# First attention of a two-layer kernel: weights and first input loaded, split and multiplied in parts along the contraction, codes loaded last

**Profiler page.** One profiled execution on the slowest core, in us unless ns is written; L12 is line 12 of the kernel. 1 busy time (PEld: TensorE's weight loads), 2 busy tenths in 40 slices (PEclk: granted clock), 3 DMA queues, 4 the chain that ended last, 5 costly groups with the idle time before them and its releaser, 6 DMA issues.

```text
span 959.4 us, 13459 instructions
## 1 busy us (share of the span) xinstructions
PE 867.2 (90%) x5382; PEld 727.2 (76%) x5382; DVE 678.8 (71%) x814; ACT 357.6 (37%) x673; POOL 12.4 (1%) x15
## 2 busy tenths in 40 slices
PE   2879999999869999999989999999995799896997
PEld 2769888988757888788867888888784344685996
DVE  5698979979847997888876887444443574775764
ACT  5366565666453312121221212222221010674553
POOL 1100000000000000000000000000001000000000
PEclk9999999999969999999998999999997799897999
DMA  7002112020316001010000101005526603521000
GB/s 271 23 6 73 45 40 62 23 78 2 130 63 258 17 16 33 1 33 16 16 17 17 52 0 56 1 0 234 183 109 234 248 1 152 242 89 44 1 0 22
DMA packets 23760, 69.77 MB, mean 73 GB/s; under 512 B 2848, under 2 KB 11424, under 8 KB 21152
## 3 DMA queue, kind: packets, MB, share of 16 engines
q1 hardware_dynamic: 23232, 67.52, 19.2%
q0 software_dynamic: 480, 1.57, 0.4%
HBM read 55.98 MB, written 13.11 MB: 72 GB/s over the span
## 4 chain that ended last, share of the span: by engine, by line
PE 83%; DVE 7%; ACT 5%; DMA 3%; issue 2%; POOL 0%; SPq 0%; DVEq 0%; ACTq 0%
PE PS L701 24%; PE PS L719 11%; PE PS L564 10%; PE PS L829 6%; PE PS L914 5%; PE PS L585 5%; PE PS L633 4%; PE PS L767 4%; PE PS L926 2%; PE PS L877 2%; PE PS L608 1%; PE PS L599 1%; PE PS L620 1%; DMA h_dram<-h_tile 1%; ACT kbd L976 1%
## 5 line engine op out<-in xcount | busy, mean ns | idle before, releaser
L701 PE MATMUL PS<-ys,wtabA 128*128 (+1 forms) x576 | 136.5, 393 | 6.9 <-DVE wtabA L1335 5.1
L701 PEld LDWEIGHTS PS<-ys,wtabA 128*128 128x128 f32 x576 | 109.2, 190 | 30.7 <-issue 7.0
L564 PE MATMUL PS<-xs,w_sb 128*128 128x256 f32 x768 | 99.8, 292 | 36.1 <-DVE xs L1347 17.0
L564 PEld LDWEIGHTS PS<-xs,w_sb 128*128 128x128 f32 x768 | 97.4, 200 | 38.0 <-issue 20.8
L1081 ACT ACTIVATE sg<-PS 128x512 f32<-128x512 f32 x44 | 26.3, 599 | 212.7 <-PE PS L701 212.7
L701 PE MATMUL PS<-ys,wtabB 128*128 (+1 forms) x384 | 89.7, 389 | 0.0
L701 PEld LDWEIGHTS PS<-ys,wtabB 128*128 128x128 f32 x384 | 72.1, 188 | 15.0
L1463 DVE TENSOR_TENSOR hf<-sg,PS 128x512 f32<-128x512 f32 x44 | 30.3, 690 | 62.3 <-ACT sg L1081 34.7
L719 PE MATMUL PS<-hs,wtabA 128*128 128x512 f32 x288 | 69.2, 389 | 0.0
L719 PEld LDWEIGHTS PS<-hs,wtabA 128*128 128x128 f32 x288 | 54.1, 188 | 11.2
L976 ACT COPY kbd<-PS 32x256 f32<-32x256 f32 x128 | 46.5, 363 | 34.2 <-PE PS L564 32.7
(11 more groups left out here) (204 smaller groups left out, 1430.8 us busy)
## 6 DMA issues: line engine op xcount, KB each, us to landing
idx_raw<-in_idx SPq DMA_DIRECT2D x22, 384.0 KB, 3.2
w_raw<-in_w SPq DMA_DIRECT2D x5, 1024.0 KB, 5.9
xr<-in_xT SPq DMA_DIRECT2D x8, 512.0 KB, 4.0
y_dram<-yc SPq DMA_DIRECT2D x8, 512.0 KB, 3.7
y_raw<-y_dram SPq DMA_DIRECT2D x4, 1024.0 KB, 8.3
x<-in_xT SPq DMA_DIRECT2D x1, 4096.0 KB, 16.0
wq_sb<-in_wq SPq DMA_DIRECT2D x2, 2048.0 KB, 7.5
h_dram<-h_tile SPq DMA_DIRECT2D x16, 256.0 KB, 2.0
```

The source lines that it names most:

```text
L564: mm = nc.tensor.matmul(out, w_sb[w][a][:, k, e * P:(e + 1) * P], xs[b][:, k, :], start=(n == 0), stop=(n == 3 * KD - 1))
L701: mm = nc.tensor.matmul(PS[:, 4 + 2 * p + q, :], w[a][:, q * D + k * P:q * D + (k + 1) * P], ys[b][:, k, bass.ds(c * CF, CF)], start=(n == ...
```

**Starting point.**

| what | before |
|---|---|
| time, median of 3 runs | 963.88 us (963.56 to 963.98) |
| the profiled execution: its own time, its span | 961.26 us, 959.4 us |
| TensorE matmul busy | 867.2 us (90%) |
| VectorE busy | 678.8 us (71%) |
| ScalarE busy | 357.6 us (37%) |
| chain that ended last | PE 83%, DVE 7%, ACT 5%, DMA 3%, issue 2% |
| mean granted TensorE clock | 0.964 of full speed |
| VectorE table unit "entry" (L1252), x55 | mean 1088 ns |

**Reference program.**

```python
# first layer, attention (Wq, Wk, Wv, Wo: 512 x 512; x: 32 x 64 x 512; 16 heads of 32)
q, k, v = proj(x, Wq), proj(x, Wk), proj(x, Wv)
beta = jnp.minimum(attention_precision, 4.0)[:, None]
scores = jnp.einsum('bhqd,bhkd->bhqk', q * beta, k) / np.sqrt(HEAD_DIM)
attn = jax.nn.softmax(jnp.where(causal, scores, lowest), axis=-1)
y = jnp.einsum('bsd,ed->bse', merged_heads(attn @ v), Wo)
# first layer, feed-forward: weights are codes 0..15 into a table of 16 numbers
gate, up = einsum(y, lut[gate_idx]), einsum(y, lut[up_idx])
x = x + einsum(silu(gate) * up, lut[down_idx])
# second layer: adapters, router, top-k attention and a dense feed-forward (not touched here)
...
```

**Change tried.** The loads of the four weights become nine parts (keys: four slices of the contraction; queries and values: two halves; output: whole), the first chunk of x two halves, in the order in which they are issued; the constants and the codes' first loads stand behind them. ScalarE and VectorE split part by part. The first keys and queries are multiplied slice by slice of the contraction in the outer loop (the output tiles in the inner one), each slice after the wait for its parts. Of the first block's 19 table units VectorE does 4 before the first turn, behind the split of x for chunk 1, and 15 in turn 0. ScalarE converts the second half of the codes after the queries' copies, and splits x for chunk 1 before it copies the values.

```diff
--- before.py
+++ after.py
@@ -258,7 +258,12 @@
         ident_made = sem("ident_made")
         zeroed = sem("zeroed")
         beta_ready = sem("beta_ready")
-        w_in = [sem(f"w_in{n}") for n in range(4)]
+        PARTS = [(1, 0, 1), (1, 1, 2), (1, 2, 3), (1, 3, 4), (0, 0, 2), (0, 2, 4), (2, 0, 2), (2, 2, 4), (3, 0, 4)]
+        NPARTS = len(PARTS)
+        w_in = [sem(f"w_in{n}") for n in range(NPARTS)]
+        x_first_in = [sem(f"x_first_in{n}") for n in range(2)]
+        x_first_hi = sem("x_first_hi")
+        x_first_lo = sem("x_first_lo")
         w_hi = sem("w_hi")
         w_lo = sem("w_lo")
         x_in = sem("x_in")
@@ -394,8 +399,8 @@
         CODES_READ = 16
         IN_TURNS = GROUPS[0][1] + 1
         BLOCK_STEPS = 5
-        UNITS_FIRST = 10
-        UNITS_TURN = [9] + [10, 9] * (IN_TURNS - 1) + [0]
+        UNITS_FIRST = 4
+        UNITS_TURN = [15] + [10, 9] * (IN_TURNS - 1) + [0]
         UNITS_STEP = [4, 4, 4, 4, 3] * (NBLK - IN_TURNS) + [0] * (NSTEP - BLOCK_STEPS * (NBLK - IN_TURNS))
         turn_unit = [UNITS_FIRST + sum(UNITS_TURN[:i]) for i in range(NCA + 1)]
         step_unit = [turn_unit[NCA] + sum(UNITS_STEP[:s]) for s in range(NSTEP + 1)]
@@ -417,23 +422,36 @@
                 sp.dma_start(idx_raw[:, :], idx[h]).then_inc(idx_in, 16)
 
             def load_x(c):
-                sp.wait_ge(x_hi, c)
-                sp.wait_ge(x_lo, c)
+                if c == 1:
+                    sp.wait_ge(x_first_hi, 2)
+                    sp.wait_ge(x_first_lo, 2)
+                else:
+                    sp.wait_ge(x_hi, c - 1)
+                    sp.wait_ge(x_lo, c - 1)
                 sp.dma_start(xr[:, :, :], xT[:, :, c * CA:(c + 1) * CA]).then_inc(x_in, 16)
 
             def store_y(c):
                 sp.wait_ge(y_copied, 2 * c + 2)
                 sp.dma_start(y_dram[:, :, c * CA:(c + 1) * CA], yc[:, :, :]).then_inc(y_stored, 16)
 
+            def load_w(m):
+                n, k0, k1 = PARTS[m]
+                sp.dma_start(w_raw[n][:, k0:k1, :], w0[n][:, k0:k1, :]).then_inc(w_in[m], 16)
+
+            def load_first_x(n):
+                sp.dma_start(xr[:, 2 * n:2 * n + 2, :], xT[:, 2 * n:2 * n + 2, 0:CA]).then_inc(x_first_in[n], 16)
+
+            load_w(0)
+            load_first_x(0)
+            load_w(1)
+            load_first_x(1)
+            for m in range(2, NPARTS):
+                load_w(m)
+            sp.dma_start(beta[:, :], cond).then_inc(consts_in, 16)
+            sp.dma_start(mask[:, :], causal).then_inc(consts_in, 16)
             sp.dma_start(lut_sb[:, :], lut).then_inc(lut_in, 16)
             load_idx(0)
-            sp.dma_start(w_raw[1][:, :, :], w0[1]).then_inc(w_in[1], 16)
-            sp.dma_start(xr[:, :, :], xT[:, :, 0:CA]).then_inc(x_in, 16)
             load_idx(1)
-            sp.dma_start(beta[:, :], cond).then_inc(consts_in, 16)
-            sp.dma_start(mask[:, :], causal).then_inc(consts_in, 16)
-            for n in (0, 2, 3):
-                sp.dma_start(w_raw[n][:, :, :], w0[n]).then_inc(w_in[n], 16)
             load_x(1)
             load_idx(2)
             load_x(2)
@@ -526,7 +544,7 @@
             nc.gpsimd.affine_select(out=ident[:, :], in_=ident[:, :], compare_op=ALU.not_equal, fill=1.0,
                                     base=0, pattern=[[-1, P]], channel_multiplier=1).then_inc(ident_made, 1)
             nc.gpsimd.memset(kbd[:, :, :, :], 0.0).then_inc(zeroed, 1)
-            pool.wait_ge(w_lo, 4)
+            pool.wait_ge(w_lo, NPARTS)
             nc.gpsimd.memset(probT[:, :, :, :], 0.0).then_inc(zeroed, 1)
             nc.gpsimd.memset(onesr[:, :], 1.0).then_inc(zeroed, 1)
 
@@ -567,9 +585,41 @@
                     if e % 2:
                         mm.then_inc(done, 1)
 
+            def part_ready(m):
+                pe.wait_ge(w_hi, m + 1)
+                pe.wait_ge(w_lo, m + 1)
+
+            def first_keys():
+
+                for k in range(KD):
+                    part_ready(k)
+                    if k % 2 == 0:
+                        pe.wait_ge(x_first_hi, k // 2 + 1)
+                        pe.wait_ge(x_first_lo, k // 2 + 1)
+                    first_slice(1, k, 6, k_done)
+
+            def first_queries():
+
+                pe.wait_ge(k_copied, 2)
+                for k in range(KD):
+                    if k % 2 == 0:
+                        part_ready(KD + k // 2)
+                    first_slice(0, k, 6, q_done)
+
+            def first_slice(w, k, bank0, done):
+
+                for e in range(KD):
+                    out = PS[:, bank0 + e // 2, (e % 2) * CA:(e % 2 + 1) * CA]
+                    for n, (a, b) in enumerate(PASSES):
+                        mm = nc.tensor.matmul(out, w_sb[w][a][:, k, e * P:(e + 1) * P], xs[b][:, k, :],
+                                              start=(k == 0 and n == 0 and e % 2 == 0), stop=(k == KD - 1 and n == 2),
+                                              skip_group_check=True)
+                    if k == KD - 1 and e % 2:
+                        mm.then_inc(done, 1)
+
             def keys(c):
-                pe.wait_ge(x_hi, c + 1)
-                pe.wait_ge(x_lo, c + 1)
+                pe.wait_ge(x_hi, c)
+                pe.wait_ge(x_lo, c)
                 project(1, 6, k_done)
 
             def queries(c):
@@ -581,6 +631,8 @@
                 for t in range(NP_):
                     n = 0
                     for k in range(KD):
+                        if c == 0 and t == 0 and k % 2 == 0:
+                            part_ready(KD + 2 + k // 2)
                         for a, b in PASSES:
                             mm = nc.tensor.matmul(PS[:, 4 + t, :], xs[a][:, k, t * P:(t + 1) * P], w_sb[2][b][:, k, :],
                                                   start=(n == 0), stop=(n == 3 * KD - 1))
@@ -658,18 +710,11 @@
                     values(i + 1)
                 attend(i)
 
-            pe.wait_ge(w_hi, 1)
-            pe.wait_ge(w_lo, 1)
+            first_keys()
+            first_queries()
+            values(0)
+            part_ready(NPARTS - 1)
             pe.wait_ge(ident_made, 2)
-            keys(0)
-            pe.wait_ge(w_hi, 2)
-            pe.wait_ge(w_lo, 2)
-            queries(0)
-            pe.wait_ge(w_hi, 3)
-            pe.wait_ge(w_lo, 3)
-            values(0)
-            pe.wait_ge(w_hi, 4)
-            pe.wait_ge(w_lo, 4)
             pe.wait_ge(v_copied, 2)
             turn(0, first=True)
             for i in range(1, NCA - 1):
@@ -957,15 +1002,22 @@
                 hi, _, whole, _ = block_tables(blk)
                 nc.scalar.copy(hi, whole).then_inc(tab_hi, 1)
 
+            def part_high(m):
+                n, k0, k1 = PARTS[m]
+                act.wait_ge(w_in[m], 16)
+                nc.scalar.copy(w_sb[n][0][:, k0:k1, :], w_raw[n][:, k0:k1, :]).then_inc(w_hi, 1)
+
+            def first_x_high(n):
+                act.wait_ge(x_first_in[n], 16)
+                nc.scalar.copy(xs[0][:, 2 * n:2 * n + 2, :], xr[:, 2 * n:2 * n + 2, :]).then_inc(x_first_hi, 1)
+
+            part_high(0)
+            first_x_high(0)
+            part_high(1)
+            first_x_high(1)
+            for m in range(2, NPARTS):
+                part_high(m)
             convert(0)
-            order = (1, 0, 2, 3)
-            for m, n in enumerate(order):
-                act.wait_ge(w_in[n], 16)
-                nc.scalar.copy(w_sb[n][0][:, :, :], w_raw[n][:, :, :]).then_inc(w_hi, 1)
-                if m == 0:
-                    act.wait_ge(x_in, 16)
-                    nc.scalar.copy(xs[0][:, :, :], xr[:, :, :]).then_inc(x_hi, 1)
-                    convert(1)
 
             def copy_keys(c, bank):
 
@@ -990,7 +1042,7 @@
 
             def split_x(c):
                 act.wait_ge(v_done, 2 * c)
-                act.wait_ge(x_in, 16 * c + 16)
+                act.wait_ge(x_in, 16 * c)
                 nc.scalar.copy(xs[0][:, :, :], xr[:, :, :]).then_inc(x_hi, 1)
 
             def exps(c):
@@ -1055,8 +1107,9 @@
             copy_keys(0, 0)
             copy_keys(0, 1)
             copy_queries(0)
+            convert(1)
+            split_x(1)
             copy_values(0)
-            split_x(1)
             turn(0, first=True)
             turn(1, second=True)
             for i in range(2, NCA - 2):
@@ -1337,34 +1390,36 @@
             SOFT = 8
 
 
-            def split_w(m, n):
+            def part_low(m):
+                n, k0, k1 = PARTS[m]
                 dve.wait_ge(w_hi, m + 1)
-                nc.vector.tensor_tensor(w_sb[n][1][:, :, :], w_raw[n][:, :, :], w_sb[n][0][:, :, :].bitcast(F32),
-                                        ALU.subtract).then_inc(w_lo, 1)
+                nc.vector.tensor_tensor(w_sb[n][1][:, k0:k1, :], w_raw[n][:, k0:k1, :],
+                                        w_sb[n][0][:, k0:k1, :].bitcast(F32), ALU.subtract).then_inc(w_lo, 1)
+
+            def first_x_low(n):
+                dve.wait_ge(x_first_hi, n + 1)
```

(28 more changed lines are left out.)

**Predicted.** TensorE bounds the turns almost without gaps, with VectorE just as full in turn 0; 5.5 us later keys plus 1.5 us slow matmuls make 7.0 us slower, 970.9 us, 8 times in 10 between 967.5 and 973.5.

**Effect.** Slower: a run takes 0.60% more time than it did.

The kernel after takes 969.65 us (median, 969.07 to 971.66) against 963.85 us before: a ratio of 1.0060, 95% interval 1.0044 to 1.0077, slower by 5.8 us. Its profiled execution took 969.9 us by its own time, with a span of 968.1 us.

The account below looks back on a forecast made before the run.

Parts of the forecast that it names:

- The longer end of turn 0: End of VectorE's turn 0: six more table units, together about 7.3 us on top of the 10.15 us there.
- The start: Before turn 1's keys: key copies at about 17 us, queries at 23 instead of 27.80, those keys about 3.2 us sooner.
- the value copies behind the split of x: ScalarE before turn 0: the split of x now stands ahead of the value copies, giving 1 to 1.5 us back.
- The first masking: VectorE, turn 0: four units behind the split of x take about 3.6 us, so masking gains only 1.5 us.
- Softmax: Turn 0: softmax ends about 1.8 us sooner, ahead of the six added units.
- The next keys: TensorE's keys of turn 2, held by VectorE's split 5.5 us later, start near 77.4 instead of 71.86; some 10 us idle.
- The clock: TensorE's keys of turn 2 run slow after its idling, as the first keys did: 1.5 us added.
- The sum: Whole kernel: 5.5 + 1.5 = 7.0 us slower, which later turns have no slack to take back.

**Why the prediction was right on the sum and wrong on the start.**

The main cause of the 5.8 us is where VectorE's table units stand. The change took ten units of the first block out of the time before the first turn, in which VectorE mostly waits, and put four behind the split of x for chunk 1 and six more at the end of turn 0, ahead of the splits of x and of the output that TensorE's next keys wait for (the keys of a turn are made one turn ahead). With those units put back into the idle time and all else of the change kept (but the second half of the codes converted earlier, for these units), the kernel took 963.71 us, 0.9988 of the kernel before (0.9971 to 1.0004); with the units moved in the kernel before and nothing else changed, it took 970.99 us, 1.0071 (1.0049 to 1.0094). The units had not been wholly free in their old place: without them between the weight splits the first keys began at 13.22 us instead of 16.88, but of this only 0.61 us was left at the keys of turn 1 (42.88 against 43.49). The change itself is at 1.0060 (1.0044 to 1.0077). So the units are the loss, and loads in parts, products by slices and late loads of the codes, taken together, neither lose nor gain that can be seen. How much of it belongs to the four units and how much to the six, no run separates.

- **The longer end of turn 0.** The prediction added six units, 7.3 us, to the stretch at the end of VectorE's turn. The trace shows 17.04 us (59.04 to 76.08) instead of 10.15, so 6.9 us. This step was right. The operations that it was priced with ran in the same turn of the kernel before, 1.07 us for a selection and 1.86 us for a predicated copy, and took 1.07 and 1.94 in their new place.
- **The start.** This step failed. The prediction had the key copies at about 17 us, the first queries at 23 and the keys of turn 1 about 3.2 us sooner than before. They came at 19.97, 26.02 and, for the keys of turn 1, 0.25 us sooner (43.24 against 43.49). The queries thus began 1.78 us sooner where 4.8 had been forecast, and these 3.0 us are nearly the whole miss. Two things were wrong. First the sum: with the last weight 2 us sooner than 17.64, its high part of 1.90 us and the conversion of 0.83 us, both of which the prediction put ahead of the key copies in ScalarE's list, the copies come at about 18.4 us and not at 17. Then the load: the last weight landed at 17.41 us, only 0.2 us sooner. By then the queues had moved 5.18 MB (rows below), 0.38 MB more than the weights, the first x and the constants, which make 4.80 MB. So nearly all of the first load of codes (0.39 MB), issued at 8.62 us, had gone through beside the last weight, and only the second was out of the way. And by 9 us the queues had moved 2.01 MB, against 2.31 MB before. At about 400 GB/s, the rate of the later windows below, these are some 1.0 and 0.75 us, an estimate. What the prediction gave back for the value copies behind the split of x, 1 to 1.5 us, was about right: the values began 1.61 us sooner (33.29 against 34.90), and the scores, which wait for these copies, at 41.34 us, as before (41.36).
- **The first masking.** Forecast 1.5 us sooner, it came 1.1 us later (44.49 against 43.39), since the four units behind the split of x took 3.3 us (41.18 to 44.49) and that split came only 2.1 us sooner (40.03 against 42.12). Softmax ended 0.4 us later instead of 1.8 us sooner. Part of that shift was taken up where VectorE used to wait 0.65 us for the exponentials.
- **The next keys.** Forecast 5.5 us later, they were 6.73 us later (78.59 against 71.86), held by VectorE's split of the output as the prediction said. TensorE idled 7.54 us before them, not some 10.
- **The clock.** Forecast 1.5 us, the 48 matmuls took 8.31 us instead of 5.98, so 2.33. The granted clock was 0.50, the level of 1.2 GHz, in the first 4.0 us after TensorE's 7.54 us of idling, and 1.00 (2.4 GHz) from 86.9 to 92.7 us. With TensorE fed 52 extra matmuls in that wait the same 48 took 5.99 us at a clock of 1.00, and the kernel was at 1.0015 of the kernel before (0.9997 to 1.0032). The Trainium skill ("TensorE: Matmul & The Clock Gate", "Part 1: The HAM clock gate") says that the clock has only a half and a full level and that how busy TensorE has been sets which; this trace agrees on the levels, with 0.50 and 1.00 (values between are means over a stretch), and the run with the extra matmuls fits the rest.
- **The sum.** By the trace the terms are -0.25 + 6.98 + 2.33 = 9.06 us against a forecast of 7.0, and the spans differ by 8.7 us. The timed medians differ by 5.8 us. That the total was forecast near the measured one, although its start term was 3 us too good, was luck in part: the timed medians lie closer together than the two profiled executions, as that of the kernel before took 961.26 us by its own time, against a timed median of 963.85, and that of the kernel after 969.9 against 969.65. One thing bears on it: in the trace of before the queries of turn 1 ran at full clock (6.02 us), in that of the kernel with the units put back they took 7.51 us, and the next keys 7.46 us. In the kernel after they took 7.50 us too, but there TensorE still waited 7.54 us for VectorE at the end of the turn. So such a fall in turn 0 would lengthen the kernel before, and not the kernel after. That this makes up the difference was not tried.

What the queues had moved up to 17.41 us in the kernel after, and then up to 17.64 us in the kernel before:

```profile
DMA packets 2409, 5.18 MB, mean 297 GB/s; under 512 B 495, under 2 KB 1135, under 8 KB 2281
```

```profile
DMA packets 1824, 5.59 MB, mean 317 GB/s; under 512 B 416, under 2 KB 1056, under 8 KB 1312
```

The load rate in windows of the kernel after (2 to 14 us) and then of the kernel before (3 to 15 us); the last two columns are DMA share and GB/s:

```profile
2.00:8.00 6.00, 1.86 (x9) 1.89 (x10) 2.08 (x4) 2.49 (x5) 1.23 (x1) 1.00 0.93 283
8.00:14.00 6.00, 6.00 (x36) 6.00 (x36) 3.74 (x5) 3.72 (x5) 0.00 (x0) 1.00 1.01 396
```

```profile
3.00:9.00 6.00, 0.00 (x0) 0.00 (x0) 0.00 (x0) 2.46 (x2) 0.23 (x1) 1.00 0.99 372
9.00:15.00 6.00, 0.00 (x0) 0.00 (x0) 4.02 (x4) 3.85 (x4) 0.00 (x0) 1.00 1.04 416
```

While the 256 KB parts of keys and x were on their way the DMA engines were busy 93% of the time and moved 283 GB/s in packets of 1.5 KB on average (1.70 MB in 1134 packets); once the larger parts followed, 396 GB/s in packets of 4.0 KB (2.38 MB in 597). From 2 to 8 us the queues moved 268 GB/s in the kernel with the units put back and 267 GB/s in the one with the extra matmuls, which both keep these parts, and 329 GB/s in the kernel before. That the size of the pieces sets the rate fits these rows, but no run changed it alone; the order of the loads changed with it. The Trainium skill ("DMA: Bandwidth & Descriptors", "Bandwidth") has a table, taken on loads that GpSimd issues, in which the rate grows with the size of a load, and it advises loads of 1 MiB and more; the direction agrees here, on loads that SyncE issues.

**What to carry to other kernels.**

When work that feeds a later stage moves, look at what the engine did in the time from which it comes: if it was idle there, the work was free, and the same operations cost their full length wherever the engine is busy and another waits for what stands behind them. An early start of one stage is worth only what comes out past the next thing in each engine's list: here the first keys were begun 10.7 us sooner (6.14 against 16.88) and all but 0.25 us was lost in ScalarE's list: to the last weight and a conversion ahead of the key copies, and to the split of x ahead of the value copies. Price a wait of TensorE with the slow matmuls behind it, not with its length alone.

**What was not expected of the hardware.**

The granted clock fell at different places in executions of nearly the same work: 48 keys of a turn took 7.49 us at 133 us in the trace of before and at 172.64 us in that of after, and 5.98 or 5.99 us in the other turns behind the same wait of 2.07 or 2.08 us. The granted clock was 0.77 in both of the slow stretches, and 1.00 in the turns from 102.43 us of before and from 111.49 us of after. And with the first weights loaded in quarters the first loads moved 283 GB/s where they had moved 372, and the last weight landed at 17.41 us with one of the two loads of codes beside it, where it had landed by 17.64 us with both of them ahead.
